# DLRM tower, batch 2048: dense features read transposed from DRAM, sixteen gathered tables in four groups of four, head and tail reordered

## The chip, the cores and the metric

The kernel runs on one core of one Trainium2 chip. The metric is the device time of one execution in microseconds; the time before is 367.56 us, the median of three runs (366.95 to 368.07).

## The reference

For each of 2048 samples there are 27 vectors of 128 floats: the dense features x and one row of each of 26 embedding tables. The reference takes all 351 products of pairs of them, concatenates x, the products and x again, and runs a three-layer network.

```python
e = jnp.stack([tbl_0[ids[:, 0]], ..., tbl_25[ids[:, 25]]], axis=1)
combined = jnp.concatenate([dense_features[:, None, :], e], axis=1)      # (2048, 27, 128)
interactions = jnp.einsum('bfd,bgd->bfg', combined, combined)
z = jnp.concatenate([dense_features, interactions[:, iu, ju]], axis=1)   # iu, ju = triu_indices(27, k=1)
h = jnp.concatenate([z, dense_features], axis=1)                         # (2048, 607)
h = jnp.maximum(h @ W_top1 + b_top1, 0.0)                                # 512
h = jnp.maximum(h @ W_top2 + b_top2, 0.0)                                # 256
y = h @ W_top3                                                           # 1
```

## The kernel before

**Work.** The batch is cut into 8 turns of 256 samples (`TURNS`, `COLS`), each of two halves of 128 (h = 2i and 2i + 1 for turn i). Every feature has to stand in `xt` (SBUF, 128 dimensions on the partitions, then sample, then feature 0 to 26), in one of three slots, one per half. Feature 0 is x, features 1 to 16 are the larger or gathered tables, features 17 to 26 the ten smallest ones.

- *Gathered tables.* GpSimd issues one indirect DMA per table and half (L352, 256 in all), which puts 128 rows into `rows_sb`; it waits for `turned` before it writes over a buffer. TensorE transposes the rows (`turn_rows`, L664) in groups of up to four into a bank of `turn_ps`, and ScalarE copies each group to `xt` (`copy_turned`, L391). The dense rows are loaded by SyncE (`load_dense`, L222) as row 0 of `rows_sb`, so there are 17 transposes per half, in five groups of 4, 4, 4, 4 and 1.
- *Selected tables.* The ten small tables are kept in SBUF, split into a high and a low part (`tab_hi` by ScalarE, L361; `tab_lo` by VectorE, L497). VectorE makes a one-hot matrix of the ids (`make_onehot`, L522, 8 instructions per table of 1000 rows, in a ring of 16 slots), TensorE multiplies it with the table (`select`, L649, 16 matmuls), ScalarE copies the result to `xt` (L380, L384, L385).
- *Products.* `grams(h, b, piece)` (L678) makes the 27x27 products of 32 samples per piece, four pieces a half. VectorE copies two pieces at a time to `gram_sb` (`copy_gram`, L534). For turns 0 to 6 SyncE writes `gram_sb` to DRAM (`write_z`, L249) and reads it back as z, one pair per partition, in 15 DMAs (`read_z`, L258). In the last turn this is done by halves: `write_half` (L264), `read_half` (L270, 15 DMAs for the first half, 8 for the second) and `read_rest` on ScalarE's queue (L455, the other 7).
- *Network.* VectorE splits z and x into high and low parts (`split_z`, L553 and L555; `split_x`, L543 and L545, once per half from the strided column 0 of `xt`) and h1 (`split_h1`, L569). TensorE runs `layer1` (L693, L695), `layer2` (L705) and `result` (L712) of turn i - 2 between the tables of turn i, and for the last turn `last_dense`, `last_chunk` and `last_layer2` (L777, L784, L795). SyncE stores the 256 results of a turn with four DMAs (`store_y`, L280 and L285).

**Order.** Nothing is scheduled by a tool: each engine runs its own list, written by hand in the functions `turn(i)`, and semaphores join them. In a turn TensorE takes tables k = 0 to 9 in order, with transposes, Gram pieces and network layers at fixed k. VectorE makes the one-hots one to two tables ahead and puts the rest between them. SyncE's list is in order too: a DMA whose semaphore is not there holds all that follow. The lists of the head (before the first table) and of the tail (after the last one) are written out.

## Time and profile before

| | us |
|---|---|
| median of three runs | 367.56 (366.95 to 368.07) |
| the profiled execution, its own time | 364.05 |
| its span, first to last instruction | 362.3 |
| TensorE matmuls busy | 325.4 (90%) |
| VectorE busy | 270.1 (75%) |
| GpSimd busy (gathers) | 247.1 (68%) |
| ScalarE busy | 180.2 (50%) |

The span is the stretch that the rows below cover; the execution's own time has 1.75 us more around it. The page gives busy time and shares over the whole span. As the kernel has a head, seven similar turns and a tail, the shares hide which engine is waited for in which of them, and the windows and the timeline are read for that. TensorE's granted clock is 0.999 of full speed over the span.

### The profile page before, as it was taken

Reading aid. Unit: us, or ns where it says so; the run is one execution under the profiler, and the core shown is the slowest. Engines: PE = TensorE matmul, PEld = TensorE weight load, DVE = VectorE, ACT = ScalarE, POOL = GpSimd, SP = SyncE. Lnnn points to the kernel's source line nnn. Section 1 sums busy time; section 2 is a strip of 40 time slices with the busy share of each in tenths; the row PEclk is TensorE's granted clock in tenths of the full one; section 3 lists DMA queues with packets and bytes.
Section 4 is the critical chain, followed back from the end, with each engine's and each line's share of the span. In section 5 each row is a group of like instructions: output and inputs, shape, how many; then the busy total and the mean of one; then the engine's idle time right before and its main releaser. Section 6 shows DMA issues by size and latency. Waiting matters only on the chain.

```text
span 362.3 us, 14646 instructions
## 1 busy us (share of the span) xinstructions
PE 325.4 (90%) x6352; PEld 302.8 (84%) x6352; DVE 270.1 (75%) x783; ACT 180.2 (50%) x295; POOL 247.1 (68%) x264
## 2 busy tenths in 40 slices
PE   0677799979899999999999999999999999997675
PEld 0666688868799999998999999998999899996575
DVE  3999989987997678876976878876885978814221
ACT  2456548553545544454556453563546454555214
POOL 3777777777777777777777777777777777774000
PEclk9999999999999999999999999999999999999999
DMA  7998534465335633182336432383226433341220
GB/s 210 268 265 198 153 97 126 130 209 152 103 82 168 164 104 81 55 265 74 95 80 190 143 104 81 107 217 99 69 78 205 130 104 69 141 105 37 70 74 0
DMA packets 34057, 46.26 MB, mean 128 GB/s; under 512 B 20360, under 2 KB 23560, under 8 KB 33993
## 3 DMA queue, kind: packets, MB, share of 16 engines
q1 hardware_dynamic: 24890, 28.31, 27.4%
q0 software_dynamic: 8192, 16.79, 16.9%
q8 instruction: 50, 0.82, 0.9%
q10 hardware_dynamic: 911, 0.22, 0.3%
q14 instruction: 14, 0.11, 0.1%
HBM read 38.21 MB, written 7.09 MB: 125 GB/s over the span
## 4 chain that ended last, share of the span: by engine, by line
PE 70%; DVE 16%; DMA 6%; SPq 4%; ACT 2%; issue 2%; DVEq 0%; ACTq 0%
PE select_ps L649 34%; PE gram_ps L678 12%; DVE onehot L522 10%; PE mlp_ps L693 8%; PE turn_ps L664 7%; PE mlp_ps L705 5%; DVE tab_lo L497 3%; PE mlp_ps L695 2%; SPq L270 2%; SPq L258 2%; DMA xt<-in_tbl 2%; DMA half_dram<-gram_sb 2%; DMA z_dram<-gram_sb 1%; DVE w1z_lo L508 1%; PE gram_ps L795 1%
## 5 line engine op out<-in xcount | busy, mean ns | idle before, releaser
L352 POOL DMA_INDIRECT rows_sb<-in_tbl,idx x256 | 246.2, 962 | 82.8 <-issue 74.4
L522 DVE TENSOR_SCALAR onehot<-ids_sb,row_ids_f 125x256 fp32r<-125x256 int32 x640 | 199.6, 383 | 18.6 <-DMA ids_sb<-in_ids_cols 17.4
L649 PE MATMUL select_ps<-onehot,tab_hi 125*128 125x256 f32 x640 | 165.5, 296 | 22.1 <-DVE tab_lo L497 10.5
L649 PE MATMUL select_ps<-onehot,tab_lo 125*128 125x256 f32 x640 | 158.0, 284 | 0.0
L649 PEld LDWEIGHTS select_ps<-onehot,tab_hi 125*128 125x128 f32 x640 | 122.7, 192 | 28.9 <-issue 23.1
L649 PEld LDWEIGHTS select_ps<-onehot,tab_lo 125*128 125x128 f32 x640 | 123.1, 192 | 0.0
L391 ACT COPY xt<-turn_ps 128x512 f32<-128x512 f32 (+1 forms) x80 | 87.3, 1091 | 26.2 <-PE turn_ps L664 25.3
L380 ACT COPY xt<-select_ps 128x256 f32<-128x256 f32 x50 | 33.8, 695 | 54.8 <-PE select_ps L649 42.2
L678 PEld LDWEIGHTS gram_ps<-xt 128*27 128x27 f32 x4096 | 44.7, 104 | 17.9 <-issue 10.4
L678 PE MATMUL gram_ps<-xt 128*27 128x27 f32 x4096 | 53.8, 192 | 6.2 <-issue 3.5
L534 DVE COPY gram_sb<-gram_ps 128x432 f32<-128x432 f32 x32 | 19.3, 604 | 39.6 <-PE gram_ps L678 39.5
L664 PE MATMUL turn_ps<-ident,rows_sb 128*128 128x128 f32 x272 | 44.2, 277 | 0.1
L664 PEld LDWEIGHTS turn_ps<-ident,rows_sb 128*128 128x128 f32 x272 | 30.7, 140 | 1.4 <-issue 0.5
L384 ACT COPY xt<-select_ps 128x128 f32<-128x128 f32 x30 | 13.1, 437 | 34.1 <-PE select_ps L649 25.0
L569 DVE TENSOR_TENSOR h_lo<-late,h_hi 128x256 fp32r<-128x256 f32 x32 | 14.1, 440 | 19.4 <-ACT h_hi L401 11.4
L693 PE MATMUL mlp_ps<-z_hi,w1z_hi 117*128 117x256 f32 x84 | 25.1, 299 | 2.8 <-DVE z_lo L555 2.8
L693 PE MATMUL mlp_ps<-z_hi,w1z_lo 117*128 117x256 f32 x84 | 23.7, 283 | 0.0
L693 PE MATMUL mlp_ps<-z_lo,w1z_hi 117*128 117x256 f32 x84 | 23.7, 282 | 0.0
L398 ACT ACTIVATE late<-mlp_ps,b_sb 128x256 f32<-128x256 f32 x28 | 13.3, 476 | 20.0 <-PE mlp_ps L695 20.0
L693 PEld LDWEIGHTS mlp_ps<-z_hi,w1z_hi 117*128 117x128 f32 x84 | 16.0, 190 | 3.4 <-DVE z_lo L555 2.2
L705 PE MATMUL mlp_ps<-h_hi,w_hi 128*128 128x256 f32 x56 | 16.3, 292 | 0.0
L693 PEld LDWEIGHTS mlp_ps<-z_lo,w1z_hi 117*128 117x128 f32 x84 | 16.0, 191 | 0.0
(82 smaller groups left out, 262.6 us busy)
## 6 DMA issues: line engine op xcount, KB each, us to landing
ids_sb<-in_ids_cols SPq DMA_DIRECT2D x24, 384.0 KB
z_dram<-gram_sb SPq DMA_DIRECT2D x7, 864.0 KB, 4.4
rows_sb<-in_tbl,idx POOLq DMA_INDIRECT x256
xt<-in_tbl SPq DMA_DIRECT2D x8, 448.0 KB
late<-z_dram SPq DMA_DIRECT2D x84, 26.0 KB
rows_sb<-in_dense SPq DMA_DIRECT2D x16, 64.0 KB
ids_sb<-in_ids_cols SPq DMA_DIRECT2D x8, 128.0 KB
late<-in_w SPq DMA_DIRECT2D x4, 256.0 KB
```

What stands on the lines that cost most here:

```text
L352: gp.indirect_dma_start(out=rows_sb[:, h % 2, f, :], out_offset=None, in_=gathered_tables[f - 1], in_offset=bass.IndirectOffsetOnAxis(ap=i ...
L380: act.copy(xt[:, s:s + 2, :, R + k:R + k + 1].rearrange("d a p f -> d a (p f)"), select_ps[:, bank, 0:COLS].rearrange("d (a p) -> d a p", a=2)
L391: act.copy(xt[:, h % SLOTS, :, g * GROUP:g * GROUP + n].rearrange("d p f -> d f p"), turn_ps[:, t % 2, 0:n * P].rearrange("d (f p) -> d f ...
L398: act.activation(h1[:, u % 2, :], mlp_ps[:, u % 2, 0:COLS], ACT.Relu, bias=b1_sb[:, u:u + 1]).then_inc(mlp_copied, 1)
L522: ins = dve.tensor_scalar(onehot[:, (c0 + c) % RING, :], ids_sb[0:VP, n % 2, k % IDS_PART, :], row_ids_f[:, int(k == NS - 1), r:r + 1], No ...
L534: dve.tensor_copy(dst, gram_ps[:, b, 0:HQ * F].rearrange("p (q g) -> p g q", g=F)).then_inc(gram_copied, 1)
L569: dve.tensor_tensor(h1_lo[:, u, :], h1[:, u % 2, :], h1_hi[:, u, :].bitcast(F32), ALU.subtract).then_inc(h1_lo_ready, 1)
L649: mm = pe.matmul(select_ps[:, s % 2, 0:COLS], tab[:, VAT[k] + r, :], onehot[:, (c0 + c) % RING, :], start=(r == 0 and tab is tab_hi), stop ...
L664: mm = pe.transpose(turn_ps[:, t % 2, m * P:(m + 1) * P], rows_sb[:, h % 2, g * GROUP + m, :], ident[:, :])
L678: mm = pe.matmul(gram_ps[j * QUAD:j * QUAD + F, b, q * F:(q + 1) * F], xt[:, s, p, :], xt[:, s, p, :], start=True, stop=True, tile_positio ...
L693: pe.matmul(o, w[:, c, u, :], z[:, c, :], start=(c == 0 and n == 0), stop=False)
L705: mm = pe.matmul(mlp_ps[:, u % 2, 0:COLS], w[:, c, m, :], h[:, c, :], start=(c == 0 and n == 0), stop=(c == C1 - 1 and n == 2))
```

## The change

The host hands in the dense features transposed, as `dense_t` (128 x 2048). One DMA per turn (`load_x`) brings 128 x 256 of them to a new buffer `x_sb`. VectorE copies them from there to column 0 of `xt` (`place_x`, two copies a turn), and splits them for the network directly from `x_sb`, once a turn of 256 samples (`split_x(i)`, a turn later than before, as the network runs two turns behind). `rows_sb` and the transposes now hold the 16 gathered tables alone: four groups of four per half, in the last half 4, 4, 4, 3 and 1.

In the head, SyncE issues the load of `idx` (before on ScalarE's queue), the ids of the first table alone, table 0, and then the other ids. In the tail, TensorE runs `layer2(LAST - 1, 0)` between the Gram pieces of the last half, ScalarE issues the write of the second half of the products, `split_z` stands ahead of `copy_gram(2 * i, 0)` in every turn, and `store_y` is one DMA with the four result rows instead of four DMAs.

The core of the diff (the signature, the buffers, the waits that follow from the new counts and the changed argument of the layer-1 matmul are left out):

```diff
-    GROUPS = -(-R // GROUP)
+    GROUPS = NG // GROUP
...
+    def tables_of(h, g):
+
+        if h == HALVES - 1 and g >= GROUPS - 1:
+            return (NG - GROUP, NG - 1) if g == GROUPS - 1 else (NG - 1, NG)
+        return g * GROUP, (g + 1) * GROUP
+
+    def groups(h):
+        return GROUPS + 1 if h == HALVES - 1 else GROUPS
...
-            def load_dense(h):
-                if h >= 2:
-                    sp.wait_ge(turned, (h - 2) * GROUPS + 1)
-                sp.dma_start(rows_sb[:, h % 2, 0, :], dense[h * P:(h + 1) * P, :]).then_inc(dense_in[h % 2], DMA)
+            def load_x(i):
+                if i >= 2:
+                    sp.wait_ge(x_split, 2 * (i - 1))
+                sp.dma_start(x_sb[:, i % 2, :], dense_t[:, i * COLS:(i + 1) * COLS]).then_inc(x_in[i % 2], DMA)
...
                     sp.wait_ge(mlp_copied, (i + 1) * U)
-                    for j in range(NJ):
-                        sp.dma_start(out_turn[i, j], y_sb[j * QUAD:j * QUAD + 1, :].rearrange("o (a q) -> o a q", a=2)
-                                     ).then_inc(y_out, DMA)
+                    sp.dma_start(out_turn[i], rows.rearrange("j (a q) -> j a q", a=2)).then_inc(y_out, DMA)
                 else:
                     sp.wait_ge(last_copied, U)
-                    for j in range(NJ):
-                        sp.dma_start(out_last[i, j:j + 1], y_sb[j * QUAD:j * QUAD + 1, :]).then_inc(y_out, DMA)
-
-            load_ids(0, 0)
+                    sp.dma_start(out_last[i], rows).then_inc(y_out, DMA)
...
+            sp.dma_start(idx[:, :, :], idx_in_order).then_inc(idx_in, DMA)
+            sp.dma_start(ids_sb[:, 0, 0:1, :], ids_cols[0:1, 0:1, :].to_broadcast([P, 1, COLS])).then_inc(ids_first, DMA)
             load_table(0)
+            sp.dma_start(ids_sb[:, 0, 1:IDS_PART, :],
+                         ids_cols[0:1, 1:IDS_PART, :].to_broadcast([P, IDS_PART - 1, COLS])).then_inc(ids_in[0], DMA)
             load_table(1)
-            load_dense(0)
             load_table(2)
             load_ids(0, 1)
+            load_x(0)
             load_table(3)
-            load_dense(1)
...
-            load_dense(2)
+            load_x(1)
...
                 load_ids(i, 2)
-                load_dense(2 * i + 1)
...
-                if i < LAST:
-                    load_dense(2 * i + 2)
...
                 read_z(i - 1)
+                if i < LAST:
+                    load_x(i + 1)
                 if i >= 2:
                     store_y(i - 2)
             write_half(0)
             read_half(0, runs)
-            write_half(1)
             read_half(1, runs[0::2])
...
-                for g in range(GROUPS):
+                for g in range(groups(h)):
                     if h >= 2:
-                        gp.wait_ge(turned, (h - 2) * GROUPS + g + 1)
-                    for f in range(max(g * GROUP, 1), min((g + 1) * GROUP, R)):
+                        gp.wait_ge(turned, (h - 2) * GROUPS + min(g, GROUPS - 1) + 1)
+                    for f in range(*tables_of(h, g)):
...
                 if k == 0 and i:
                     act.wait_ge(gram_ready, 4 * i - 2)
-                    act.wait_ge(x_split, 4 * i - 2)
...
-                    if i and k in (1, 2):
-                        copy_turned(2 * i - 1, k + 2)
+                    if i and k == 1:
+                        copy_turned(2 * i - 1, 3)
...
-                    if 4 <= k < 9:
-                        copy_turned(2 * i, k - 4)
+                    if 5 <= k < 9:
+                        copy_turned(2 * i, k - 5)
...
                 if i == LAST:
                     layer1(i - 1, 1)
+                    layer1(i - 1, 2)
                     copy_turned(2 * i + 1, 3)
-                    layer1(i - 1, 2)
                     layer1(i - 1, 3)
                     copy_turned(2 * i + 1, 4)
-                    for c in range(C2):
-                        layer2(i - 1, c)
+                    layer2(i - 1, 0)
+                    act.wait_ge(gram_copied, 4 * TURNS)
+                    act.dma_start(half_dram[1], gram_half[:, 1, :, :]).then_inc(half_out[1], DMA)
+                    layer2(i - 1, 1)
                     result(i - 1)
...
-            act.dma_start(idx[:, :, :], idx_in_order).then_inc(idx_in, DMA)
...
-                if k % IDS_PART == 0:
+                if i == 0 and k == 0:
+                    dve.wait_ge(ids_first, DMA)
+                elif k % IDS_PART == int(i == 0 and n == 0):
                     dve.wait_ge(ids_in[n % 2], (i * (NPART // 2) + n // 2 + 1) * DMA)
...
-            def split_x(h):
-                hi, lo = x_halves(x_hi, h // 2), x_halves(x_lo, h // 2)
-                x = xt[:, h % SLOTS, :, 0:1].rearrange("d (j q) f -> d j (q f)", j=NJ)
-                dve.wait_ge(turned_copied, h * GROUPS + 1)
-                if h >= 4 and h % 2 == 0:
-                    dve.wait_ge(mlp_ready, (h // 2 - 2) * U + C1)
-                dve.tensor_copy(hi[:, h % 2, :, :], x).then_inc(x_split, 1)
-                dve.wait_ge(x_split, 2 * h + 1)
-                dve.tensor_tensor(lo[:, h % 2, :, :], x, hi[:, h % 2, :, :].bitcast(F32), ALU.subtract
+            def place_x(i):
+                dve.wait_ge(x_in[i % 2], (i // 2 + 1) * DMA)
+                if i:
+                    dve.wait_ge(gram_ready, 4 * i - 2)
+                    if i == 1:
+                        dve.wait_ge(lo_ready, NS)
+                for a in range(2):
+                    dve.tensor_copy(xt[:, (2 * i + a) % SLOTS, :, 0], x_sb[:, i % 2, a * P:(a + 1) * P]
+                                    ).then_inc(x_placed, 1)
+
+            def split_x(i):
+                dve.wait_ge(x_in[i % 2], (i // 2 + 1) * DMA)
+                if i:
+                    dve.wait_ge(mlp_ready, (i - 1) * U + C1)
+                x = in_order(x_sb[:, i % 2, :], i)
+                dve.tensor_copy(as_z(x_hi[:, :], i), x).then_inc(x_split, 1)
+                dve.wait_ge(x_split, 2 * i + 1)
+                dve.tensor_tensor(as_z(x_lo[:, :], i), x, as_z(x_hi[:, :].bitcast(F32), i), ALU.subtract
                                   ).then_inc(x_split, 1)
...
                     first_turn()
+                    place_x(0)
                 else:
                     make_onehot(i, 2)
                     copy_gram(2 * i - 2, 1)
+                    place_x(i)
...
-                split_x(2 * i)
+                    split_x(i - 1)
                 if i < LAST:
                     make_onehot(i + 1, 0)
                     make_onehot(i + 1, 1)
-                copy_gram(2 * i, 0)
-                split_x(2 * i + 1)
                 if i:
                     split_z(i - 1)
+                copy_gram(2 * i, 0)
...
             copy_gram(2 * LAST + 1, 1)
+            split_x(LAST)
...
-                    pe.wait_ge(dense_in[h % 2], (h // 2 + 1) * DMA)
-                pe.wait_ge(gathered[h % 2][g], (h // 2 + 1) * (DMA * (n - 1 if g == 0 else n)))
+                rounds = h // 2 + 1 if g < GROUPS else 1
+                pe.wait_ge(gathered[h % 2][g], DMA * (GROUP * (rounds - 1) + f1 - f0))
...
-                for m in range(n):
-                    mm = pe.transpose(turn_ps[:, t % 2, m * P:(m + 1) * P],
-                                      rows_sb[:, h % 2, g * GROUP + m, :], ident[:, :])
+                for f in range(f0, f1):
+                    mm = pe.transpose(turn_ps[:, t % 2, (f - f0) * P:(f - f0 + 1) * P],
+                                      rows_sb[:, h % 2, f, :], ident[:, :])
...
                 if b == 0 and piece == 0:
-                    pe.wait_ge(turned_copied, (h + 1) * GROUPS)
+                    pe.wait_ge(turned_copied, h * GROUPS + groups(h))
+                    pe.wait_ge(x_placed, h + 1)
...
-                    if i and k in (1, 2):
-                        turn_rows(2 * i - 1, k + 2)
+                    if i and k == 1:
+                        turn_rows(2 * i - 1, 3)
...
-                    if 4 <= k < 9:
-                        turn_rows(2 * i, k - 4)
+                    if 5 <= k < 9:
+                        turn_rows(2 * i, k - 5)
...
                     layer1(i - 1, 1)
                     grams(2 * i, 1, 1)
+                    layer1(i - 1, 2)
                     turn_rows(2 * i + 1, 3)
-                    layer1(i - 1, 2)
                     layer1(i - 1, 3)
                     turn_rows(2 * i + 1, 4)
...
             grams(2 * LAST + 1, 0, 0)
             grams(2 * LAST + 1, 0, 1)
+            layer2(LAST - 1, 0)
             grams(2 * LAST + 1, 1, 0)
             grams(2 * LAST + 1, 1, 1)
-            for m in range(C2):
-                layer2(LAST - 1, m)
+            layer2(LAST - 1, 1)
             result(LAST - 1)
...
-    given = {"dense": inputs["r_dense_features"], "idx": idx, "ids_cols": by_turn,
+    given = {"dense_t": np.asarray(inputs["r_dense_features"]).T, "idx": idx, "ids_cols": by_turn,
```

VectorE's list at the end of turn 1 and the start of turn 2. `onehot` rows are the ids matrices of two tables (x16) or one (x8), `gram_sb<-gram_ps` is `copy_gram`, and `w_lo` is the last weight split. Before:

```order
L508 TENSOR_TENSOR w_lo<-late,w_hi 128x512
L543 CAST x_hi<-xt 128x4x32
L545 TENSOR_TENSOR x_lo<-xt,x_hi 128x4x32
L522 TENSOR_SCALAR onehot<-ids_sb,row_ids_f 125x256 x16
L534 COPY gram_sb<-gram_ps 128x27x16
L543 CAST x_hi<-xt 128x4x32
L545 TENSOR_TENSOR x_lo<-xt,x_hi 128x4x32
L553 CAST z_hi<-late 117x768
L555 TENSOR_TENSOR z_lo<-late,z_hi 117x768
L522 TENSOR_SCALAR onehot<-ids_sb,row_ids_f 125x256 x8
L534 COPY gram_sb<-gram_ps 128x27x16
L522 TENSOR_SCALAR onehot<-ids_sb,row_ids_f 125x256 x8
```

And with the change:

```order
L522 TENSOR_TENSOR w_lo<-late,w_hi 128x512
L568 CAST x_hi<-x_sb 128x256
L570 TENSOR_TENSOR x_lo<-x_sb,x_hi 128x256
L538 TENSOR_SCALAR onehot<-ids_sb,row_ids_f 125x256 x16
L578 CAST z_hi<-late 117x768
L580 TENSOR_TENSOR z_lo<-late,z_hi 117x768
L550 COPY gram_sb<-gram_ps 128x27x16
L538 TENSOR_SCALAR onehot<-ids_sb,row_ids_f 125x256 x8
L550 COPY gram_sb<-gram_ps 128x27x16
L560 COPY xt<-x_sb 128x128 x2
L538 TENSOR_SCALAR onehot<-ids_sb,row_ids_f 125x256 x8
```

One pair of split instructions is gone, the first copy of products moved from ahead of the z split to behind it, and two copies to `xt` stand ahead of the last one-hots shown.

SyncE's list at the head, from its first DMA; `xt<-in_tbl` and `gram_sb<-in_tbl` are halves of one table, 112 and 13 partitions. Before:

```order
L229 DMA ids_sb<-in_ids_cols 128x768
L236 DMA xt<-in_tbl 112x1024
L237 DMA xt<-in_tbl 13x1024
L236 DMA xt<-in_tbl 112x1024
L237 DMA xt<-in_tbl 13x1024
L222 DMA rows_sb<-in_dense 128x128
L236 DMA xt<-in_tbl 112x1024
L237 DMA xt<-in_tbl 13x1024
L229 DMA ids_sb<-in_ids_cols 128x768
L236 DMA gram_sb<-in_tbl 112x1024
L237 DMA gram_sb<-in_tbl 13x1024
```

And with the change:

```order
L300 DMA idx<-in_idx 128x256
L301 DMA ids_sb<-in_ids_cols 128x256
L251 DMA xt<-in_tbl 112x1024
L252 DMA xt<-in_tbl 13x1024
L303 DMA ids_sb<-in_ids_cols 128x512
L251 DMA xt<-in_tbl 112x1024
L252 DMA xt<-in_tbl 13x1024
L251 DMA xt<-in_tbl 112x1024
L252 DMA xt<-in_tbl 13x1024
L244 DMA ids_sb<-in_ids_cols 128x768
L237 DMA x_sb<-in_dense_t 128x256
L251 DMA gram_sb<-in_tbl 112x1024
```

Two thirds of the first ids moved behind table 0, `idx` came in front, and the dense load ahead of table 3 is 128x256 instead of 128x128.

## Rows read from the trace of the kernel before

**Rows 1.** The page, part 4: the chain that ended last, shares of the span by engine.
```profile
PE 70%; DVE 16%; DMA 6%; SPq 4%; ACT 2%; issue 2%; DVEq 0%; ACTq 0%
```

**Rows 2.** Windows: length, busy us of PE, PEld, DVE, ACT, POOL; clock, DMA share, GB/s.
```profile
60.00:95.00 35.00, 30.71 (x661) 27.39 (x652) 31.33 (x87) 18.30 (x31) 26.76 (x28) 1.00 0.50 148
...
127.00:165.00 38.00, 37.94 (x769) 36.06 (x768) 29.84 (x91) 19.26 (x29) 28.86 (x31) 1.00 0.44 125
```

**Rows 3.** Timeline of the head: start, duration, engine, line, [idle before and its releaser].
```profile
6.68 1.25 POOL L352 DMA_INDIRECT rows_sb<-in_tbl,idx  x1 [5.06 <-DMA idx<-in_idx]
7.92 1.04 ACT L361 CAST tab_hi<-xt 125x1024 fp32r<-125x1024 f32 x1 [5.39 <-DMA xt<-in_tbl]
...
15.67 1.05 ACT L361 CAST tab_hi<-gram_sb 125x1024 fp32r<-125x1024 f32 x1 [2.90 <-DMA gram_sb<-in_tbl]
...
17.35 1.27 DVE L497 TENSOR_TENSOR tab_lo<-gram_sb,tab_hi 125x1024 fp32r<-125x1024 f32 x1
```

**Rows 4.** The page, part 2: GB/s moved in 40 slices of 9.06 us.
```profile
GB/s 210 268 265 198 153 97 126 130 209 152 103 82 168 164 104 81 55 265 74 95 80 190 143 104 81 107 217 99 69 78 205 130 104 69 141 105 37 70 74 0
```

**Rows 5.** The gathers queue in 16 to 17 us: packets, MB, share of 16 engines.
```profile
q0 software_dynamic: 61, 0.11, 48.0%
```

**Rows 6.** Timeline of VectorE, turn 1.
```profile
57.80 1.10 DVE L508 TENSOR_TENSOR w1z_lo<-late,w1z_hi 117x512 fp32r<-117x512 f32 x1 [0.16 <-ACT w1z_hi L368]
```

**Rows 7.** Timeline of VectorE, end of turn 1 and start of turn 2.
```profile
88.27 0.28 DVE L543 CAST x_hi<-xt 128x128 fp32r<-128x128 f32 x1
...
89.87 0.73 DVE L553 CAST z_hi<-late 117x768 fp32r<-117x768 f32 x1 [0.87 <-DMA late<-z_dram]
...
94.00 0.59 DVE L534 COPY gram_sb<-gram_ps 128x432 f32<-128x432 f32 x1
94.51 2.58 DVE L522 TENSOR_SCALAR onehot<-ids_sb,row_ids_f 125x256 fp32r<-125x256 int32 x8
```

**Rows 8.** Timeline of TensorE, first matmul of table 3 in turn 2.
```profile
95.99 0.36 PE L649 MATMUL select_ps<-onehot,tab_hi 125*128 125x256 f32 x1 [0.44 <-DVE onehot L522]
```

**Rows 9.** Timeline of TensorE, turn 3, around a group of one transpose.
```profile
135.88 0.28 PE L649 MATMUL select_ps<-onehot,tab_hi 125*128 125x256 f32 x1
136.00 0.28 PE L649 MATMUL select_ps<-onehot,tab_lo 125*128 125x256 f32 x1
...
136.15 0.36 PE L649 MATMUL select_ps<-onehot,tab_hi 125*128 125x256 f32 x1
136.35 0.28 PE L649 MATMUL select_ps<-onehot,tab_lo 125*128 125x256 f32 x1
```

**Rows 10.** Timeline of VectorE, start of turn 3.
```profile
133.24 2.43 DVE L522 TENSOR_SCALAR onehot<-ids_sb,row_ids_f 125x256 fp32r<-125x256 int32 x8
```

**Rows 11.** Timeline of the tail: SyncE, VectorE, then TensorE.
```profile
317.70 7.27 SPq L258 DMA_DIRECT2D late<-z_dram  x15
...
327.08 0.55 DVE L553 CAST z_hi<-late 117x768 fp32r<-117x768 f32 x1
...
343.22 0.61 DVE L534 COPY gram_sb<-gram_ps 128x432 f32<-128x432 f32 x1 [2.73 <-PE gram_ps L678]
...
328.68 0.39 PE L693 MATMUL mlp_ps<-z_hi,w1z_hi 117*128 117x256 f32 x1 [2.06 <-DVE z_lo L555]
```

**Rows 12.** Chain of waits in the tail: start, duration, what.
```profile
334.48 3.09 DMA half_dram<-gram_sb
...
344.73 2.44 DMA half_dram<-gram_sb
...
347.95 1.71 DMA late<-half_dram
```

**Rows 13.** Timeline of TensorE, Gram products of the last half.
```profile
338.56 1.70 PE L678 MATMUL gram_ps<-xt 128*27 128x27 f32 x176 [1.20 <-ACT xt L391]
342.30 0.86 PE L678 MATMUL gram_ps<-xt 128*27 128x27 f32 x80 [2.05 <-issue]
```

**Rows 14.** Timeline of SyncE, the last four stores.
```profile
359.94 1.13 SPq L285 DMA_DIRECT2D out<-y_sb  x4
```

60 lines of the change are left out of this document (32 added, 28 removed).

## Prediction

> **What bounds the kernel now.** I read the chain of waits first, then windows over the stretches it names, then each engine's timeline where two stretches meet. In the chain TensorE holds 70%, VectorE 16%, transfers 6% and SyncE's queue 4% [rows 1]. The windows say where. From turn 2 on TensorE has no gap (127 to 165 us: busy 37.94 of 38.00), so only TensorE work taken away counts there. In turn 1 (60 to 95 us) it is busy 30.71 of 35.00 us beside VectorE's 31.33 [rows 2]. Behind 327 us the chain passes from one engine to the next through copies and transfers [rows 11, 12]. In the head, up to about 42 us, the chain runs through VectorE's one-hots and low parts, so an earlier start there moves everything. The profiled execution took 364.05 us with a span of 362.3 us, 3.5 us under the median of 367.56; I work out a difference on the span and apply it to the median. About 0.3% (1.1 us) is what a measurement of this kernel can tell from no change.
>
> **Head.** ScalarE gets table 0 at 7.92 us [rows 3]. Ahead of that table's last byte stood 128 KB of `idx`, 384 KB of ids and 512 KB of table; now 128 + 128 + 512. 256 KB less, at 268 GB/s [rows 4], is 1.0 us, the most this can give. It does not last, because table 3 is awaited next: its high part starts at 15.67 us after a wait of 2.90, and ends at 16.72, while VectorE takes its low part at 17.35 [rows 3]. That is 0.63 us of room, and more bytes now stand ahead of table 3. The dense load is 128 KB instead of 64 KB (+0.25 us). And GpSimd, which waits for `idx` until 6.68 us [rows 3], starts sooner: the 384 KB of ids that `idx` shared the engines with are 1.5 us at that rate, and the slow first slice (210 GB/s [rows 4]) may give as much again. That is 1 to 3 gathers of 64 KB, about 0.5 us more ahead of table 3; where the gathers' queue runs beside the loads it takes up to 48.0% of the engines [rows 5]. Table 3 then lands 0.7 us later, its high part ends at 17.4, and VectorE is where it was. I take **-0.1 us**; the ends are -0.7 (nothing is added ahead of table 3, so its room is won) and +0.4 (table 3 lands 1.1 us later).
>
> The rule in the Trainium skill, DMA: Bandwidth & Descriptors, section "Queues, rings and completion order", is that a transfer engine goes round the queues that have work, a packet from each; by it an earlier start of the gathers is paid by the tables, and the trace agrees (48.0% beside a busy load queue).
>
> **Turn 1 and the start of turn 2.** Here VectorE leads. `place_x` adds two copies of 128 columns. The nearest row is the cast of the same shape, 0.28 us [rows 7]; two in a row I put at 0.5 us, between 0.3 and 0.7. In turn 1 the pair stands ahead of the weight split at 57.80, which had waited 0.16 us for ScalarE [rows 6]: +0.34 us on VectorE's list up to the write of z, and so on the landing of z. Of the two `split_x` pairs at the end of the turn one stays; the other stood in the wait for z and gives nothing back. Then the order matters. Before, `copy_gram` and that pair were done while z was on its way, and VectorE still waited 0.87 us for z, until 89.87 [rows 7]. Now it waits about 2 us with nothing to do, splits z and only then copies the products: 0.51 us (94.00 to 94.51 for such a copy [rows 7]) that now falls on the path. Behind it comes `place_x(2)`, another 0.5 us. The one-hots of table 3 come 0.34 + 0.51 + 0.5 = 1.35 us later than at 94.51. TensorE already waited 0.44 us for them at 95.99 [rows 8], so all of it passes: **+1.35 us**. The ends are +0.6 (the copies are cheap and z lands sooner) and +1.7.
>
> The Trainium skill, VectorE: DVE Perf Modes, section "The TRN2 errata", puts a copy inside SBUF at 58 cycles plus the elements, these halved in a fast mode, at 0.96 GHz: 0.13 to 0.19 us each, an estimate from the page. By it the two pairs would cost 0.2 to 0.5 us less and the sum would be 365.4 to 365.7; no row here shows a copy of this shape.
>
> **Transposes.** 17 per half become 16, and the group of one goes. From the matmul at 135.88 to the next one are 0.12 us; from that at 136.00 to the second one behind the lone transpose, at 136.35, are 0.35 us instead of 0.24 [rows 9]. So a lone transpose costs 0.11 us. In turns 0 and 1 TensorE has waits that swallow it. From half 4 to half 14 eleven such groups go: **-1.2 us**, between -0.9 and -1.5. The last half keeps five groups. ScalarE loses 15 copies and SyncE some DMAs; neither is awaited in these turns.
>
> In the steady turns the VectorE additions are hidden. In turn 3 the one-hots of table 3 start at 133.24 [rows 10] and TensorE starts on them at 136.15 [rows 9]; the first half of them takes 1.2 us, which leaves 1.7 us, and `place_x` takes 0.5 of it. The copy of products that moved goes into VectorE's wait for TensorE's next Gram pieces. `load_x` stands right behind the z reads in SyncE's queue, and is used later than z. The four stores of a turn become one; SyncE waits next for one-hots, so nothing comes of it.
>
> **Tail.** First, z of turn 6. It was split only behind `copy_gram` and a pair of `split_x`, and TensorE waited 2.06 us, until 328.68, for it [rows 11]. SyncE was through with the z reads at 324.97 [rows 11]; such a read takes 1.71 us from issue to landing [rows 12], so the split can start at about 326.5 instead of 327.08: -0.6 us, between 0 and -1.1. Second, the write of the second half of the products. SyncE issued it at 344.73 behind its 15 reads, while the copy of the products had ended at 343.83 [rows 11]; it took 2.44 us to land, the first half's 3.09 [rows 12]. Now ScalarE issues it as soon as the products are copied. TensorE ran 176 of the 256 Gram products from 338.56, then stood 2.05 us until 342.30 without a wait that the profile shows [rows 13]. `layer2(LAST - 1, 0)`, 12 matmuls at 0.12 or 1.44 us, now stands in the middle. If the stall comes of instructions that arrive late, those 1.44 us fall into it and the copy ends at 343.4, the 0.6 us of above included; if not, they come on top. I take the first: issue at 343.45 instead of 344.73, and a landing 0.3 us slower, since SyncE's last reads are still running. Both together **-1.0 us** (+0.2 with the stall kept whole, -1.6 at best). Third, the last four stores take SyncE 1.13 us to issue [rows 14]; one takes about 0.3 us: **-0.8 us**, between -0.5 and -0.9. The reads and the network behind the second half stay as they are.
>
> **Sum.** -0.1 + 1.35 - 1.2 - 1.0 - 0.8 = -1.75, rounded to -1.7: span 360.6 us, median 367.56 - 1.7 = **365.9 us**.
>
> **Rivals.**
> - *The head's gain stays.* If table 3 lands no later than before, the whole room is won, 0.7 us: 365.2 us. For it: GpSimd issues a gather only every 1.25 us. Against it: rows 5. Chance 0.20.
> - *TensorE's stall in the tail stays.* Then `layer2` in the middle delays the second half, that uses up what ScalarE's early issue gains, and 1.0 us is not won: 366.9 us. For it: the profile names no cause for the stall. Chance 0.18.
> - *The delay at the start of turn 2 is absorbed.* If z lands sooner, as fewer loads are about, and the copies are cheap, 1.2 us are not lost: 364.7 us. Chance 0.08.
> - *The change does not shorten the path.* Gains in transposes and tail only make up for the losses: 367.6 us. Chance 0.08.
> - *Slower: VectorE behind the z split bounds every turn.* Its list from z's landing to the one-hots of table 3 is 1.0 us longer in turns 2 to 7. If z lands over 1.7 us later against TensorE than in the turn I read, the room there is gone; where it lands 0.6 us beyond that, each of the five starts of turns 3 to 7 loses 0.6 us, 3.0 us in all: 368.9 us. Against it: TensorE waits for nothing in 127 to 165 us [rows 2]. Chance 0.06.
> - The forecast itself has 0.40, with 365.2 to 366.7 as its own range.
>
> **Numbers.** Faster: 0.32 of the forecast's 0.40 (below 366.46), the head 0.20 and the absorbed delay 0.08, together 0.60. Within 0.3%: the rest of the forecast 0.08, the stall 0.18, the change without effect 0.08, together 0.34. Slower 0.06. The range, 364.2 to 367.7 us, leaves out the slower rival and the outer ends of the terms.
>
> **What would show it.** The gathers start at least 1.5 us earlier; table 3's high part starts at 16.2 us or later and its low part within 0.5 us of 17.35. VectorE waits about 2 us for z at the end of turn 1, and TensorE's first matmul on table 3 of turn 2 comes over 1 us later than 95.99. A turn from 3 to 6 is 0.2 us shorter. TensorE's wait ahead of the last `layer1` falls from 2.06 to about 1.5 us; the write of the second half is issued under 9.9 us behind the first (it was 10.25); one store ends the run. The prediction is wrong if table 3's low part starts before 16.9 us, if table 3 of turn 2 is not delayed, or if the second half follows the first no sooner than before.

## The result and the profile after

| | before | changed |
|---|---|---|
| median, runs of one session | 366.85 us (363.63 to 370.59, 20 runs) | 363.70 us (360.02 to 368.49, 20 runs) |
| ratio to before | | 0.990, interval 0.9874 to 0.9925 |
| profiled execution, its own time / span | 364.05 / 362.3 us | 364.74 / 363.0 us |

On the 367.56 us of the prediction the ratio is 363.9 us: 3.7 us less, where 1.7 us less was forecast. The direction was right, the size was not, and the value lies just under the range. Both kernels scatter by some 2% from one execution to the next, so the two profiled ones don't show the result by themselves: before's was 2.8 us under its median, the changed one's 1.0 us over it. Single profiles are used below for where the time goes, several together and the timed runs for how much. An execution that took over 1.5% more than the fastest of its kernel is left out of the ratios and not of the medians, and the profiles of e9 and e17 below are of such executions.

The page of the changed kernel, part 1 and part 4:

```profile
PE 326.6 (90%) x6336; PEld 305.4 (84%) x6336; DVE 267.1 (74%) x783; ACT 175.8 (48%) x280; POOL 247.7 (68%) x264
...
PE 69%; DVE 15%; DMA 8%; SPq 3%; issue 2%; ACT 2%; DVEq 0%
```

Transfers went from 6 to 8% of the chain. The timeline of the head (GpSimd, ScalarE, VectorE) shows where:

```profile
3.16 1.14 POOL L365 DMA_INDIRECT rows_sb<-in_tbl,idx  x1 [1.53 <-DMA idx<-in_idx]
...
19.59 1.04 ACT L374 CAST tab_hi<-gram_sb 125x1024 fp32r<-125x1024 f32 x1 [4.60 <-DMA gram_sb<-in_tbl]
...
20.67 1.23 DVE L511 TENSOR_TENSOR tab_lo<-gram_sb,tab_hi 125x1024 fp32r<-125x1024 f32 x1 [1.98 <-ACT tab_hi L374]
```

The gathers start 3.5 us sooner than in [rows 3]; table 3's high part starts 3.9 us later and VectorE's low part 3.3 us later. Turn 2 begins so (VectorE, then TensorE):

```profile
92.52 0.56 DVE L578 CAST z_hi<-late 117x768 fp32r<-117x768 f32 x1 [1.76 <-DMA late<-z_dram]
93.99 0.60 DVE L550 COPY gram_sb<-gram_ps 128x432 f32<-128x432 f32 x1
...
97.46 0.44 DVE L560 COPY xt<-x_sb 128x128 f32<-128x128 f32 x2
97.73 2.53 DVE L538 TENSOR_SCALAR onehot<-ids_sb,row_ids_f 125x256 fp32r<-125x256 int32 x8
...
99.15 0.36 PE L676 MATMUL select_ps<-onehot,tab_hi 125*128 125x256 f32 x1 [0.86 <-DVE onehot L538]
```

VectorE waits 1.76 us for z and only then copies the products, as read from the code; a pair of `place_x` costs 0.27 us. The one-hots of table 3 come 3.22 us after those of [rows 7] and TensorE's matmul 3.16 us after [rows 8], which is the 3.3 us of the head and nothing more. The tail, ScalarE and TensorE:

```profile
326.78 0.39 PE L720 MATMUL mlp_ps<-z_hi,w1z_hi 117*128 117x256 f32 x1 [1.58 <-DVE z_lo L580]
...
340.68 0.64 PE L705 MATMUL gram_ps<-xt 128*27 128x27 f32 x52
342.32 0.83 PE L705 MATMUL gram_ps<-xt 128*27 128x27 f32 x76 [1.00 <-issue]
...
343.84 0.35 ACTq L463 DMA_DIRECT2D half_dram<-gram_sb  x1
```

The stall of [rows 13] shrank from 2.05 to 1.00 us with `layer2` in the middle. The windows (columns as in [rows 2]) show what the profile page's averages hide, TensorE's granted clock near half of full speed in three places:

```profile
20.00:27.00 7.00, 5.70 (x27) 5.73 (x28) 6.33 (x15) 4.45 (x6) 5.48 (x6) 0.51 1.05 231
...
327.00:331.00 4.00, 4.00 (x81) 3.72 (x81) 0.67 (x2) 0.88 (x2) 0.80 (x1) 0.57 0.15 39
351.00:355.00 4.00, 4.00 (x23) 4.00 (x22) 0.52 (x2) 0.12 (x1) 0.00 (x0) 0.57 0.00 0
```

The kernel before had 1.00 in its windows 17 to 24, 327 to 331 and 350 to 354 us. The terms side by side, from the timelines, with a second profile of the changed kernel (e7 below). A "turn" here is the time from one `result` of TensorE to the next:

| us | before | changed | changed, e7 |
|---|---|---|---|
| start to low part of table 3 | 17.35 | 20.67 | 20.23 |
| from there to the copy of products of [rows 7] in turn 2 (94.00 us before) | 76.65 | 76.27 | 75.87 |
| to the first `result`, at the end of turn 2 | 31.33 | 31.62 | 31.57 |
| the five stretches to the sixth, turns 3 to 7 | 200.88 | 196.24 | 196.53 |
| to the write of the first half | 8.27 | 9.04 | 11.35 |
| to the write of the second half | 10.25 | 10.00 | 9.77 |
| to its first chunk's z split | 4.96 | 5.40 | 5.36 |
| to the end of the span | 12.61 | 13.76 | 13.52 |

The whole gain, and more, is in turns 3 to 7: 4.5 us, where the prediction had 1.1 of its 1.2 us. Inside them, TensorE's time by kind is the same to 0.1 us for tables and network; the transposes fell from 3.95 to 3.71 us a turn (the forecast 0.22), and the eight Gram pieces from 6.74 to 6.04 and 6.12 us. That second part was in no step.

### The profile page after: what moved, and what is told of

It reads as the page before. It is cut to its first block, busy times and chain, and to the rows that moved or that the text cites. A ratio compares the mean times of both kernels' runs of the same rounds, so it can differ in the third digit from the quotient of the medians.

```text
span 363.0 us, 14575 instructions
## 1 busy us (share of the span) xinstructions
PE 326.6 (90%) x6336; PEld 305.4 (84%) x6336; DVE 267.1 (74%) x783; ACT 175.8 (48%) x280; POOL 247.7 (68%) x264
## 4 chain that ended last, share of the span: by engine, by line
PE 69%; DVE 15%; DMA 8%; SPq 3%; issue 2%; ACT 2%; DVEq 0%
PE select_ps L676 33%; PE gram_ps L705 12%; DVE onehot L538 10%; PE mlp_ps L720 8%; PE turn_ps L690 6%; PE mlp_ps L732 4%; DMA gram_sb<-in_tbl 4%; PE mlp_ps L722 3%; DMA ids_sb<-in_ids_cols 2%; SPq L273 2%; DVE tab_lo L511 2%; DMA z_dram<-gram_sb 1%; DVE w1z_lo L522 1%; PE gram_ps L821 1%; PE select_ps L810 1%
## 5 line engine op out<-in xcount | busy, mean ns | idle before, releaser
L676 PE MATMUL select_ps<-onehot,tab_lo 125*128 125x256 f32 x640 | 159.9, 286 | 0.0
L676 PEld LDWEIGHTS select_ps<-onehot,tab_hi 125*128 125x128 f32 x640 | 124.7, 195 | 29.1 <-issue 22.8
L676 PEld LDWEIGHTS select_ps<-onehot,tab_lo 125*128 125x128 f32 x640 | 124.9, 195 | 0.0
L403 ACT COPY xt<-turn_ps 128x512 f32<-128x512 f32 (+1 forms) x65 | 79.7, 1226 | 25.1 <-PE turn_ps L690 20.9
L705 PE MATMUL gram_ps<-xt 128*27 128x27 f32 x4096 | 52.4, 193 | 4.5 <-ACT xt L403 1.2
L690 PE MATMUL turn_ps<-ident,rows_sb 128*128 128x128 f32 x256 | 40.3, 279 | 0.7 <-ACT xt L403 0.7
L690 PEld LDWEIGHTS turn_ps<-ident,rows_sb 128*128 128x128 f32 x256 | 28.9, 141 | 1.8 <-issue 0.9
L396 ACT COPY xt<-select_ps 128x128 f32<-128x128 f32 x30 | 13.1, 436 | 32.8 <-PE select_ps L676 25.1
L594 DVE TENSOR_TENSOR h_lo<-late,h_hi 128x256 fp32r<-128x256 f32 x32 | 13.7, 428 | 19.2 <-ACT h_hi L414 13.4
L578 DVE CAST z_hi<-late 117x768 fp32r<-117x768 f32 x7 | 4.1, 581 | 21.5 <-DMA late<-z_dram 19.2
L374 ACT CAST tab_hi<-xt 125x1024 fp32r<-125x1024 f32 x8 | 8.4, 1047 | 18.2 <-DMA xt<-in_tbl 18.2
```

What stands on the lines that cost most here:

```text
L403: act.copy(xt[:, h % SLOTS, :, 1 + f0:1 + f1].rearrange("d p f -> d f p"), turn_ps[:, t % 2, 0:(f1 - f0) * P].rearrange("d (f p) -> d f p" ...
L594: dve.tensor_tensor(h1_lo[:, u, :], h1[:, u % 2, :], h1_hi[:, u, :].bitcast(F32), ALU.subtract).then_inc(h1_lo_ready, 1)
L676: mm = pe.matmul(select_ps[:, s % 2, 0:COLS], tab[:, VAT[k] + r, :], onehot[:, (c0 + c) % RING, :], start=(r == 0 and tab is tab_hi), stop ...
L690: mm = pe.transpose(turn_ps[:, t % 2, (f - f0) * P:(f - f0 + 1) * P], rows_sb[:, h % 2, f, :], ident[:, :])
L705: mm = pe.matmul(gram_ps[j * QUAD:j * QUAD + F, b, q * F:(q + 1) * F], xt[:, s, p, :], xt[:, s, p, :], start=True, stop=True, tile_positio ...
```

## The experiments

Each ratio is to runs of the kernel before in the same session on the same chip. The sessions of e1 to e18 were on four chips, and the medians of the kernel before there lay between 366.7 and 367.5 us, so a difference of 1 us between two sessions says little. "Lead" is how long before TensorE starts a group of transposes GpSimd issued the last gather of that group, the smallest in half 13 (the second half of turn 6); "turns" the sum of the five stretches, with the Gram pieces of one; both from one profile each.

| run | median us (runs) | ratio (95%) | table 3 low at | turns | Gram per turn | lead |
|---|---|---|---|---|---|---|
| before | 366.85 (20) | 1 | 17.35 | 200.9 | 6.74 | 5.7 |
| changed | 363.70 (20) | 0.990 (0.987, 0.993) | 20.67 | 196.2 | 6.04 | 5.9 |
| e1 before, one store | 366.26 (12) | 1.001 (0.998, 1.004) | 17.51 | 199.1 | 6.39 | 3.4 |
| e2 old head | 365.03 (12) | 0.995 (0.992, 0.998) | 17.27 | 198.1 | 6.41 | 2.5 |
| e3 old tail | 362.72 (6) | 0.989 (0.985, 0.993) | 19.52 | 196.5 | 6.11 | 3.4 |
| e4 four stores | 364.53 (12) | 0.993 (0.989, 0.997) | 19.29 | 200.0 | 6.79 | 8.7 |
| e5 transposes only | 365.52 (12) | 0.994 (0.991, 0.998) | 17.28 | 199.4 | 6.69 | 2.8 |
| e6 products first | 362.19 (6) | 0.985 (0.979, 0.991) | 21.10 | 196.5 | 6.09 | 8.4 |
| e7 changed again | 364.10 (10) | 0.992 (0.990, 0.995) | 20.23 | 196.5 | 6.12 | 4.7 |
| e8 layer 2 last | 362.75 (6) | 0.988 (0.983, 0.993) | 20.61 | 196.8 | 6.17 | 5.6 |
| e9 old head, products first | 363.85 (13) | 0.989 (0.985, 0.992) | 19.38 | 201.7 | 6.85 | 2.9 |
| e10 idx behind table 3 | 372.81 (6) | 1.018 (1.012, 1.023) | 16.54 | 199.9 | 6.49 | 3.4 |
| e11 idx late, two more | 372.54 (6) | 1.016 (1.010, 1.021) | 16.20 | 202.1 | 7.21 | 2.5 |
| e12 products first, old tail | 361.64 (6) | 0.985 (0.981, 0.990) | 20.12 | 195.7 | 5.97 | 3.4 |
| e13 products first, turn 7 | 364.30 (6) | 0.989 (0.983, 0.995) | 20.16 | 196.7 | 6.15 | 5.9 |
| e14 products first, turns 1 to 6 | 362.19 (6) | 0.983 (0.977, 0.988) | 19.65 | 198.0 | 6.42 | 3.4 |
| e15 products first, layer 2 last | 364.01 (6) | 0.988 (0.983, 0.993) | 19.25 | 201.1 | 6.73 | 2.8 |
| e16 as e12 | 363.08 (6) | 0.986 (0.981, 0.991) | 20.27 | 196.0 | 6.01 | 3.4 |
| e17 before, new head | 369.16 (12) | 1.000 (0.996, 1.004) | 20.42 | 200.1 | 6.59 | 12.0 |
| e18 as e2 | 365.64 (12) | 0.994 (0.990, 0.998) | 17.49 | 200.1 | 6.62 | 3.2 |

### The stores: e1 and e4

```diff
-                    for j in range(NJ):
-                        sp.dma_start(out_turn[i, j], ...).then_inc(y_out, DMA)
+                    sp.dma_start(out_turn[i], y_sb[0:P:QUAD, :]...).then_inc(y_out, DMA)
```

e1 makes this edit alone (with the last store and the counts), e4 undoes it alone.

> The kernel before, with the four stores of each turn joined into one and nothing else changed. Theory S (the four stores, which keep SyncE's queue for 2.4 us of each turn, hold up TensorE inside the first Gram piece of turns 3 to 7, 64 matmuls that took 1.06, 1.41, 0.97, 2.05 and 0.78 us where other pieces take 0.67): these five pieces fall to about 0.8 us each, the five turns from result to result get 0.4 to 0.5 us shorter, and with 0.8 us at the end the run is 2.5 to 3.5 us faster (ratio about 0.992). Theory P (the prediction as it stands: nothing awaits the stores in the turns): only the end gains, 0.8 us, ratio 0.998, and the first pieces stay between 0.8 and 2 us. Theory T (the stall belongs to the lone transposes and the place in TensorE's stream): the pieces stay as they are.

> The changed kernel with four stores per turn again. Theory S: the first Gram piece of each of turns 3 to 7 goes from the change's 0.74 to 0.93 us back to 1 to 2 us, each of these turns is 0.4 to 0.5 us longer, and with the end the run is 2.5 to 3.5 us slower than the changed kernel, so about as long as the kernel before. Theory P: 0.8 us slower, turns of 39.1 to 39.5 us as in the change. Theory T: the same as P, since the lone transposes stay away.

In the traces theory S holds. Before, turn 6, SyncE's stores and TensorE's first Gram piece:

```profile
247.06 2.42 SPq L280 DMA_DIRECT2D out<-y_sb  x4
...
248.39 0.86 PE L678 MATMUL gram_ps<-xt 128*27 128x27 f32 x46
249.60 0.92 PE L678 MATMUL gram_ps<-xt 128*27 128x27 f32 x18 [0.35 <-issue]
```

The same place in e1:

```profile
246.99 0.57 SPq L279 DMA_DIRECT2D out<-y_sb  x1
...
248.45 0.95 PE L675 MATMUL gram_ps<-xt 128*27 128x27 f32 x64
```

From the first of these 64 matmuls to the instruction behind the last it is 0.88 us instead of 2.05. Over turns 3 to 7 this first piece takes 1.25, 1.30, 1.21 and 1.00 us on average with four stores (before, e4, e5, e17) and 0.71 to 0.88 us in the sixteen profiles with one. The lone transposes (theory T) are not the cause: e4 and e5 have none, and are slow here. The Gram pieces of e4 are back at 6.79 us a turn. In the timed runs as they stand theory S does not show: e1's interval includes no change, and e4 is within 0.3% of the changed kernel. The clock takes part of it: the mean granted clock of a run is 0.991 in the kernel before and 0.986 in e1; 0.989 in e4 and 0.983 in the changed kernel (30 runs). Within one kernel a run is 2.2 us longer for each 0.01 less (one slope over 276 runs of all kernels), so about 1.1 and 1.4 us of the stores' 1.8 and 3.5 us are given back there, if the slope holds between kernels as it does within one. The fit below comes back to this.

### The head and the gathers: e2, e18, e17, e10

```diff
+            load_ids(0, 0)
-            sp.dma_start(idx[:, :, :], idx_in_order).then_inc(idx_in, DMA)
-            sp.dma_start(ids_sb[:, 0, 0:1, :], ...).then_inc(ids_first, DMA)
             load_table(0)
...
+            act.dma_start(idx[:, :, :], idx_in_order).then_inc(idx_in, DMA)
```

That is e2 and e18, the changed kernel with the old head; e17 has the reverse edit in the kernel before, and e10 moves the load of idx behind `load_table(3)`.

> The changed kernel with the head as before (ids of three tables in one load ahead of table 0, idx on ScalarE's queue, x where the first dense load stood). Theory H (the gathers that start 3.5 us sooner take the transfer engines from tables 1 to 3; in the profile of the change table 3's high part starts at 19.59 us instead of 15.67): it starts at 15.7 to 16.5 us, VectorE's last one-hots of turn 0 come about 3 us sooner than in the change, and the run is 2.5 to 3 us faster than the changed kernel, ratio to before about 0.982. Theory V (the landing of table 3 varies by some us from run to run, whatever the order): the ratio stays at 0.99, and the profile can show table 3 anywhere between 15.7 and 20 us. Prediction as it stands: within 0.4 us of the changed kernel.

> The changed kernel with one load moved: idx is issued behind table 3 on SyncE's queue instead of first, so the first gather starts at about 14 us instead of 3.2, and nothing of the gathers runs beside tables 0 to 3. Theory H: table 0 some 0.4 us sooner, table 3's high part at 14 to 15.5 us, VectorE's low part of it at 17.0 to 17.4 (its own list then leads) instead of 19.3 to 20.7, and, with the gathers still 4 us ahead of the first transposes at 29 us, 1.5 to 2.5 us faster than the changed kernel: ratio 0.984 to 0.988. Theory G: the Gram pieces of turns 3 to 7 take 6.4 us a turn instead of 6.1, and half or more of it is gone. Rival: the gathers come too late for turn 0's or turn 1's transposes, and TensorE waits for them.

In e2 the high and the low part of table 3 are where they were before (ScalarE, VectorE):

```profile
16.19 1.04 ACT L370 CAST tab_hi<-gram_sb 125x1024 fp32r<-125x1024 f32 x1 [2.75 <-DMA gram_sb<-in_tbl]
```
```profile
17.27 1.22 DVE L508 TENSOR_TENSOR tab_lo<-gram_sb,tab_hi 125x1024 fp32r<-125x1024 f32 x1
```

So the late table is the new head's doing: low part at 19.2 to 21.1 us in the twelve profiles with it, 17.3 to 17.5 us in five of the six with the old one (19.4 in e9). And yet e2 is not faster than the changed kernel, and e10, where table 3 is earliest of all, is 9 us slower. GpSimd's list says why. First and last gather, before and then changed:

```profile
6.68 1.25 POOL L352 DMA_INDIRECT rows_sb<-in_tbl,idx  x1 [5.06 <-DMA idx<-in_idx]
...
329.74 0.94 POOL L352 DMA_INDIRECT rows_sb<-in_tbl,idx  x1 [0.30 <-issue]
```
```profile
326.85 0.94 POOL L365 DMA_INDIRECT rows_sb<-in_tbl,idx  x1 [0.30 <-issue]
```

255 intervals in 323.06 and 323.69 us, 1.27 us each, with no pause over 0.32 us. The profile page's 68% for GpSimd is an engine that never stops: the other 32% are the 0.30 us behind every gather and the ends of the run. Thirty-two gathers are 40.6 us a turn; before's turns took 40.2 us and kept the lead (5.4 us in half 5, 5.7 in half 13), the changed kernel's take 39.2 us and eat it: 14.7 us in half 1, 11.0, 9.4, 8.4, 7.3 and 5.9 in halves 5, 7, 9, 11 and 13. A gather lands 3.0 us behind its issue (the profile page of the changed kernel, part 6). With the old head the lead begins at 7.3 us, and in e18 it is used up in turn 5:

```profile
214.69 0.66 PE L685 MATMUL turn_ps<-ident,rows_sb 128*128 128x128 f32 x4 [2.11 <-DMA rows_sb<-in_tbl,idx]
```

In e10 the gathers start at 16.16 us and TensorE waits for rows six times, 10.8 us in all, first in turn 0:

```profile
48.75 0.78 PE L690 MATMUL turn_ps<-ident,rows_sb 128*128 128x128 f32 x4 [1.87 <-DMA rows_sb<-in_tbl,idx]
58.16 0.66 PE L690 MATMUL turn_ps<-ident,rows_sb 128*128 128x128 f32 x4 [1.32 <-DMA rows_sb<-in_tbl,idx]
```

The Trainium skill, Perfetto Trace Analysis, section "GPSIMD Engine Instruction", says to time GpSimd by the start-to-start spacing and not by the reported duration; the trace agrees, 0.94 us reported and 1.25 us apart.

> The changed kernel with the old head, once more. Theory L: the lead of the gathers is 7 us in turn 0's second half and falls to 2.5 to 3 us in turn 6, TensorE waits for rows in one or more of turns 5 to 7 (0.3 us in its first profile; 0.9 and 2.4 us with products first), and the ratio is 0.992 to 0.996 again. If the head's loss of 2.5 us counted in full, it would be at 0.985.

> The kernel before with the new head alone (idx first on SyncE's queue, the ids of table 0 apart, the first dense load behind the ids of tables 3 to 5). Theory L (the new head costs 2 to 2.5 us at table 3, and its earlier gathers pay only where turns are shorter than the gathers' pace): 1 to 2.5 us slower than before, ratio 1.003 to 1.007, the smallest lead of the gathers in turns 3 to 7 grows from 5.3 to 9 us or more, and nothing uses it. Theory G (the earlier gathers shorten the Gram stretches by themselves): turns 3 to 7 are 0.3 us shorter each, ratio 0.998 or less. Prediction on record for the head: -0.1 us.

Both came out as theory L has it in the traces. e18: lead 3.2 us, waits of 2.11, 0.30 and 0.19 us, ratio 0.994. e17: low part at 20.42 us, lead 12.0 us that nothing uses, turns as long as before but for 0.15 us each; its median is 1.7 us over before's 367.43, while the ratio is 1.000. Together e2 and e18 are 1.3 us above the changed kernel (means of 24 and 30 runs, standard error 0.5): the new head costs 2.5 to 3.5 us at table 3 and earns more than that later. Where it earns it is shown in part. The waits for rows are 2.6 us in e18 but 0.3 us in e2, whose five turns are 1.7 us longer than the changed kernel's all the same. A second difference lies in turn 1: a stall inside a Gram piece, of 1.6 to 3.1 us, stands there in five of the six profiles with the old head (not in before's) and in two of the twelve with the new one (e4, e6). What part of the 1.3 us belongs to the lead and what part to this stall was not separated; the last section has what the traces show of the stall.

The late table 3 also costs clock. TensorE then stands longer for it:

```profile
21.30 0.55 PE L676 MATMUL select_ps<-onehot,tab_hi 125*128 125x256 f32 x1 [5.44 <-ACT xt L392]
```

All thirteen profiles in which the low part of table 3 starts at 19.2 us or later show such a wait, of 2.9 to 5.4 us, and a granted clock of 0.5 that begins in that wait or at most 1.1 us behind it, between 18.4 and 22 us. None of the seven others does; they have no wait over 2.0 us there and the full clock until 28 us.

### The changed kernel again, e7, and products ahead of the z split, e6, e13, e14

> The changed kernel once more, unchanged, beside its variants on one chip. If the late table 3 (19.59 us) belongs to the new head, it starts at 18 us or later here too; if it was chance, nearer 16. TensorE's stall inside the Gram piece at about 84 us of turn 1 was absent in its first profile and 1.6 to 3.1 us in three of the six profiles so far: if it is chance, it may stand in this one. Ratio to before 0.987 to 0.993.

e7: table 3's high part at 19.15 us, no stall at 84 us, ratio 0.992: the late table is no chance.

```diff
-                if i:
-                    split_z(i - 1)
                 copy_gram(2 * i, 0)
+                if i:
+                    split_z(i - 1)
```

> The changed kernel with copy_gram(2i, 0) ahead of split_z(i - 1) again. The prediction put 0.5 us on the start of turn 2 for the move; the profile of the change shows the copy at 93.99 instead of 87.75 us, and the one-hots of table 3 of turn 2 no later than the head explains. If the copy is on the path there, this kernel is 0.3 to 0.5 us faster in turn 2; against that it splits z up to 0.6 us later in the tail. Both together: within 0.5 us of the changed kernel. Rival: the move frees nothing and costs nothing, the same time.

> The changed kernel with copy_gram(2i, 0) ahead of the z split in turn 7 alone. Theory Tail (the gain of the products-first order lies behind 325 us: layer 1 of turn 6 starts up to 0.6 us later, TensorE falls to half clock less often, the mean granted clock goes from 0.983 to 0.987 or more): about 362 us, ratio 0.986. Theory Start (it lies at the start of turn 2, where the copy is on the path, and in what follows): 364 us as the changed kernel, ratio 0.990 to 0.992.

> The changed kernel with copy_gram(2i, 0) ahead of the z split in every turn but the last. Theory Tail: 364 us as the changed kernel. Theory Start: the one-hots of table 3 of turn 2 come 0.3 to 0.5 us sooner against table 3's landing in the head than in the changed kernel, and the time is 362 us, ratio 0.986. If both e13 and e14 lie at 0.989 to 0.992, the difference seen so far was chance.

The five kernels with the old order in turns 1 to 6 and the new head (e6, e12, e14, e15, e16) average 362.4 us over 30 runs, the changed kernel 364.0 over 30, a difference of 1.5 us with a standard error of 0.5. Their mean granted clock is 0.987 against 0.983, by the slope 0.9 us of the 1.5. e13 is with the changed kernel, e14 with e6: theory Start is favoured, though six runs each don't settle it. From the low part of table 3 to the copy in turn 2 the five take 75.3 to 76.5 us and the changed kernel 75.9 and 76.3: the 0.5 us of the prediction is visible at most. The other 1 us is about what the clock makes of it; why the clock is higher stays open.

### The tail: e3 and e8

```diff
-            layer2(LAST - 1, 0)
             grams(2 * LAST + 1, 1, 0)
             grams(2 * LAST + 1, 1, 1)
+            layer2(LAST - 1, 0)
             layer2(LAST - 1, 1)
```

e8 is this edit, with ScalarE's list to match; in e3 the write of the second half is also back on SyncE behind its reads.

> The changed kernel with the write of the second half back on SyncE behind its 15 reads and layer 2 of turn 6 back behind the last Gram pieces. If the tail's part of the prediction holds (ScalarE's issue and the stall filled by layer 2), this is 0.6 to 1.0 us slower than the changed kernel: the second write comes over 10.1 us behind the first, and the stall in the last Gram pieces is about 2 us. If the change gained nothing there (in its profile the interval was 10.0 us against 10.25 before, with 1.0 us of stall left and layer 2's 1.6 us put in), the time is within 0.3 us of the changed kernel.

> The changed kernel with layer 2 of turn 6 back behind the last Gram pieces, but the write of the second half still issued by ScalarE. If layer 2 in the middle only fills a stall (the last 256 Gram matmuls took 4.54 to 4.90 us in one piece with layer 2 behind, and 2.9 to 3.6 us with it between), the write comes 0.3 to 0.6 us sooner or later, and the end of the run, with layer 2 now behind the write, is the same within 0.3 us, since TensorE waits for the reads there anyway. If the old tail is the better one (it measured 1 us under the changed kernel's median), this kernel shows which half of the edit costs: 1 us faster if it is layer 2, no difference if it is ScalarE's issue.

The stall itself answers to the place of `layer2`. In the ten profiles with `layer2` last it is 2.05 to 2.43 us, in the ten with `layer2` in the middle 0.31 to 1.00 us. TensorE in e8:

```profile
338.99 1.83 PE L705 MATMUL gram_ps<-xt 128*27 128x27 f32 x193 [1.21 <-ACT xt L403]
343.11 0.72 PE L705 MATMUL gram_ps<-xt 128*27 128x27 f32 x63 [2.29 <-issue]
```

Seen in the traces, from the first write to the first chunk of the second half takes 15.2 to 15.7 us with the old tail (before, e1, e3, e5, e12) and 14.5 to 15.4 us with the new one (changed, e2, e4, e6, e7, e9, e13, e14, e18): about 0.6 us won (e16 and e17, at 16.9 and 16.7 us, have a half-clock stretch there). In the times e3 and e8, six runs each, are 1.0 us under the changed kernel's median, not over it; e15 below makes the same move from e6 and lies 1.8 us over e6's median, so the sign is not settled. What the edit wins is less than what a half-clock stretch costs: from the first chunk to the end takes 12.3 us at full clock with one store and 13.5 to 13.8 with such a stretch.

### Combinations: e5, e12 and e16, e15, e9, e11

e5 keeps of the change only the transposed dense features and the four groups; the others put the edits shown above together.

> The changed kernel with the old head, the old tail, the copy of products ahead of the z split again and four stores: of the change only the dense features laid out transposed and the four groups of four are left. If the lone transposes are worth what the prediction says (11 times 0.11 us) and place_x costs little (0.27 us a pair in the profile of the change, and 0.2 us of it at a place that waits anyway), this is 0.8 to 1.2 us faster than before, ratio 0.9975, and each of the turns 3 to 7 has 3.7 us of transposes instead of 3.94. Theory X (the transposes carry the whole result, since four groups also leave TensorE and ScalarE out of step less often): 2 to 3 us faster, ratio 0.993.

3.71 us of transposes a turn and a ratio of 0.994, about 2 us less: in the times the largest gain of any one part, above the 0.8 to 1.2 us expected, and with theory X in size. Its profile has 1.5 us of it in the five turns, 1.2 us of that in the transposes; the rest is open.

> The changed kernel with copy_gram(2i, 0) ahead of the z split and the whole old tail (layer 2 last, the write of the second half on SyncE behind its reads). Each of the two edits alone measured 1 to 2 us under the changed kernel, from 6 runs each. If that was real, this one is at ratio 0.982 to 0.986; if it was chance, at 0.989 to 0.992. In the profile: interval between the two writes 10.5 us or more (9.3 to 10.0 with the new tail); layer 1 of turn 6 starts up to 0.6 us later than with z split first.

> The kernel of the run with products first and the whole old tail, once more. Its first measurement was 361.4 us (6 runs), ratio 0.985. If that holds it is 0.983 to 0.987 again; if it was chance, 0.988 or more. In the profile the turns 3 to 7 take 39.1 to 39.3 us each, the interval between the two writes is 10.5 us or more, and the first gather starts at 3.2 us.

0.985 and 0.986: the best version that was run twice, 1.4 to 1.5% under the kernel before. (e14 has 0.983 from one set of six runs, with an interval that holds both.)

> The changed kernel with products first in all turns and layer 2 of turn 6 behind the last Gram pieces; ScalarE still issues the write of the second half. If both single effects are real (2 us and 1 to 1.7 us under the changed kernel), ratio 0.980 to 0.983; if only the order of products is, 0.985; in the profile the last 256 Gram matmuls take 4.6 to 4.9 us in one stretch.

e15 (products first and `layer2` last, ScalarE's write kept) was to reach 0.980 to 0.983 and gave 0.988; its trace shows the limit:

```profile
292.47 0.66 PE L690 MATMUL turn_ps<-ident,rows_sb 128*128 128x128 f32 x4 [2.85 <-DMA rows_sb<-in_tbl,idx]
```
```profile
293.00:297.00 4.00, 4.00 (x25) 4.00 (x24) 1.01 (x4) 2.09 (x3) 2.97 (x4) 0.62 0.19 50
```

TensorE waited 2.85 us for rows in turn 7, with the new head, and then had 0.62 of its clock.

> The changed kernel with the old head and with copy_gram(2i, 0) ahead of the z split again. Theory H (the new head puts table 3's high part 2 to 3 us later, and about 2 us of that still stand at turn 2): table 3's high part near 16 us, turn 2's result near 126.8 instead of 127.7 to 129.9, and a time 1 to 2 us under that of the same kernel with the new head (361.9 us mean of 6, ratio 0.985). Theory G (what the head loses comes back in turns 3 to 7: with the old head their Gram pieces took 6.4 us a turn in one profile, with the new one 6.04 to 6.17): the Gram pieces take 6.4 us a turn here too, and the ratio is no better than 0.988.

> A version put together from the parts that measured best: idx behind table 3, copy_gram(2i, 0) ahead of the z split, layer 2 of turn 6 behind the last Gram pieces, the write of the second half still by ScalarE, one store a turn. If the parts add up: 1.5 to 2 us for the head, up to 1 us each for the other two, ratio 0.978 to 0.984. If the clock takes it back (the changed kernel has a mean granted clock of 0.983 where before has 0.991, and a run is 2 to 3 us longer for each 0.01), no better than 0.985.

e9 (old head, products first) waited 0.91 and 2.40 us in turns 5 and 7 and gave 0.989, and e11 (idx late, products first, layer 2 last) ten times, 1.016, both against the hope that the parts add up.

The 264 timed runs of all kernels but e10 and e11 can be fitted together by least squares, with one term for each part. It is an estimate, as it takes the parts to add:

| part | forecast | fitted | fitted with a term for the granted clock |
|---|---|---|---|
| dense features transposed, four groups | -0.4 | -3.0 (0.45) | -2.5 (0.3) |
| new head | -0.1 | -1.0 (0.3) | -1.3 (0.2) |
| one store for four | -0.8 | -1.0 (0.35) | -2.1 (0.25) |
| z split ahead of the copy, turns 1 to 6 | +0.5 in turn 2 | +0.6 (0.4) | +0.5 (0.3) |
| `layer2` in the middle, write on ScalarE | -1.0, with what the earlier z split gives | +0.6 (0.45) | +0.1 (0.3) |

In us, standard errors in brackets. The forecast of the first row is the prediction's -1.2 for the transposes with its 0.34 and 0.5 us for `place_x`. As an edit can bring a half-clock stretch itself, the third column is what it does to the time, and the fourth what it does beside the clock.

## Why the prediction was right or wrong

- **The stores: the step that failed by its mechanism.** "The four stores of a turn become one; SyncE waits next for one-hots, so nothing comes of it." The step asked who waits for SyncE and not what else runs while SyncE issues four DMAs in 2.42 us. TensorE's Gram matmuls do, and lose 0.4 us a turn in their first piece alone. The five turns are 1.8 us shorter with one store in e1's profile and 3.5 us longer with four in e4's, and the fit gives the one store 2.1 us at equal clock, where the sum had 0.8 for the last store alone; without the clock term it gives 1.0 us, so about half of this was paid back. That instructions arrive late while the stores are issued is argued from "issue" as the releaser; it was not shown.
- **The head: mis-sized, and its worth not seen.** The low part of table 3 was to stay within 0.5 us of 17.35 and came at 20.67. Between the start of the gathers and table 3's high part there are now 13 gathers instead of 6, seven more where the step had 1 to 3. The direction of the rule on transfer engines that go round their queues (the Trainium skill, DMA: Bandwidth & Descriptors, "Queues, rings and completion order") was right; the count was not. What the step missed altogether is that GpSimd's list has no slack: the gathers' start is a lead that short turns use up. The sign that TensorE's first matmul on table 3 of turn 2 would come over 1 us late did show, 3.16 us, but by this delay and not by the reason given; that is luck.
- **Turn 1 and turn 2, +1.35 us: mis-sized; most of it is not there.** The stretch to the copy in turn 2 shrank by 0.4 and 0.8 us in the changed kernel, and by 0.4 us in e17, which has the new head and neither `place_x` nor the new order. So these two add nothing that the profiles show. With the old head the stretch grew by 0.5 and 1.0 us (e2, e18), but both of these profiles hold a stall of 2.6 and 2.9 us in turn 1 that before's has not. `place_x` costs 0.27 us a pair, not 0.5; the page VectorE: DVE Perf Modes of the Trainium skill ("The TRN2 errata") had 0.13 to 0.19 us a copy, and the trace agrees. z comes sooner against the head. The move of the copy behind the z split does cost, as said there, by the fit about the 0.5 us said.
- **Transposes, -1.2 us: right.** 0.24 us a turn in turns 3 to 7, against 0.22. That e5, which has little else, gained 2 us and not the 0.4 us of the two terms together is only in part the smaller `place_x`; the rest is open.
- **Tail, -1.0 us, and last store, -0.8 us: half of it in the traces.** The stall comes of instructions that arrive late, as the prediction took it (last section), it did shrink with `layer2` in the middle, and the two writes stand 10.00 and 9.77 us apart where under 9.9 was said. The z split did not gain: VectorE waited for z until 13.1 us behind its write, and before, with the copies ahead, it began 13.3 us behind it. The single store is worth 0.4 us at the end (12.6 to 12.3 us from the first chunk to the end at full clock). All of it is covered when the clock halves, and in the times the tail gained nothing.
- **The clock was in no step.** Mean granted clock 0.991 before, 0.983 changed: by the slope 1.8 us given back, an upper bound, as one of the stretches is that of the new head at 20 us, and the stretch from there to turn 2 got no longer. Another stood at layer 1 of turn 6 in eleven of the twenty profiles, the changed kernel, e2, e3 and e7 among them, and not in before, e1 and e5, but in e17. Which of the edits brings that one is open.

The sum was thus wrong in four of five terms, in both directions. None of the rivals named the stores, or the gathers as a bound; the nearest, the absorbed delay at turn 2 (364.7 us), was true of its place and not of the result.

## What to carry to other kernels

Judge how full an engine is by the start-to-start spacing of its instructions, not by its busy share: an engine at 68% can be the next bound, and then an edit that starts it sooner is worth nothing until the turns get short, and decides once they are. Ask of a group of small DMAs not only who waits for their queue, but which engine issues many short instructions at that moment. Where a long run of short matmuls stands still with "issue" as the releaser, look at the instruction queue's packets. And where executions of one kernel scatter by 2%, size each edit from several profiles and some thirty runs before adding edits up.

## What the runs showed of the hardware

- Four stores of one row each keep SyncE's queue 2.42 us, one store of the four rows 0.57 us; while the four were issued, 64 Gram matmuls took up to 2.05 us instead of 0.67.
- A gather of 128 rows of 512 bytes is issued every 1.27 us, by a reported 0.94 us and 0.30 us between.
- TensorE can stand for its own instructions. The profile page has a queue for them, 50 packets of 16 KB in every one of the 20 traces (part 3, here of the changed kernel):

```profile
q8 instruction: 50, 0.82, 1.0%
```

- Gram pieces stood still for over 0.5 us, with no wait that the profile shows, 25 times in the 20 traces: 17 times in the last half and 8 times in turn 1 (e1, e2, e4, e5, e6, e9, e11, e18). All 25 ended 1.2 to 1.5 us after a packet of that queue had landed. The 8 of turn 1 ended at the same instruction of TensorE's list, and there the packet had come 12.7 to 14.4 us behind the one before it, where the twelve traces without the stall have at most 8.4 us. So TensorE stood for this packet, as far as the order of events can say. Why it comes late in some executions is open. The slow first pieces beside the four stores are another thing: their pauses, 0.1 to 0.5 us each, stand in no such order with the packets. TensorE in e4, where the packet landed at 85.90 us; the transposes behind it ran while the granted clock was 0.5:

```profile
83.84 0.37 PE L707 MATMUL gram_ps<-xt 128*27 128x27 f32 x25
87.35 0.53 PE L707 MATMUL gram_ps<-xt 128*27 128x27 f32 x39 [3.13 <-issue]
87.81 1.12 PE L692 MATMUL turn_ps<-ident,rows_sb 128*128 128x128 f32 x4
```

- Stretches with a granted clock of 0.5 (1.2 GHz): every one of the 20 profiles has at least one, the kernel before only in its last 0.7 us. In the head of thirteen profiles one began while TensorE stood for table 3 for 2.9 to 5.4 us, or at most 1.1 us later.
